# A three-layer field-interaction kernel on one core: the closing MLP in chunks of four units, its input moved by transfers, the last units in parts

## The chip, the core and the metric

The kernel runs on one core of a Trainium2 chip, which has five engines with queues of their own: TensorE (PE, matmuls, results in PSUM), VectorE (DVE), ScalarE (ACT), GpSimd (POOL, which here also issues the gathers) and SyncE (SP, which issues transfers). They meet only at semaphores. The metric is device time in microseconds (us), the median of the runs.

## The reference, cut to what matters

`e` is (512 samples, 16 fields, 256), gathered from 16 tables. A three-layer interaction and then an MLP (the "tower") follow:

```python
def _L0_rec_ref(x, Ws, bs):
    xk = x
    outs = []
    for i in range(n_layers):                       # 3 layers
        z = jnp.einsum('bfe,bge->bfge', x, xk).reshape(B_, F_ * F_, E_)
        z = jnp.swapaxes(z, 1, 2)
        z = jnp.einsum('bcl,oc->bol', z, Ws[i]) + bs[i][None, :, None]
        z = jax.nn.relu(z)
        z = jnp.sum(z, axis=-1)
        outs.append(z)
        xk = jnp.broadcast_to(z[:, :, None], (B_, F_, E_))
    return jnp.concatenate(outs, axis=1)
...
z = _L0_rec_ref(e, L0_rec_Ws, L0_rec_bs)            # (512, 48)
h = jnp.concatenate([z.reshape(z.shape[0], -1), dense_ctx], axis=1)
h = jnp.maximum(h @ W_top1 + b_top1, 0.0)           # 64 -> 512
h = jnp.maximum(h @ W_top2 + b_top2, 0.0)           # 512 -> 256
y = h @ W_top3
```

Layer 0 multiplies every pair of fields of a sample. Layers 1 and 2 multiply the fields with the sums of the layer before, so a sample goes through three dependent stages.

## The kernel before, in words

The 512 samples are 16 units (`NU`) of 32 samples, two halves each; all is float32. In each step n of a loop over units every engine has its part:

- GpSimd gathers the rows of unit n+2 (`gather`, four indirect transfers) and makes four of the eight rows of the 8x8 block of pair products of unit n (`multiply`, `POOL_ROWS`). Units 14 and 15 have six rows on GpSimd, unit 0 has none there.
- TensorE transposes `X` into `T` (`transpose`), contracts the pair products `PR` with the weights of layer 0 into `Y`, a half at a time (`contract`), makes `YD`, the fields times the weights of layers 1 and 2 (`layer_u`), and multiplies `zx` with a 0/1 matrix so that each sum lies in all 16 rows of its sample (`spread_rows`, into `ZB`).
- ScalarE copies `T` to `XT` (`fill`) and `YD` to `U` (`read_u`), squares (`square`), and takes the relu with a sum along the row of `Y` (`sum_y`) and of `prod` (`sum_prod`, eight of 256 columns in a stage).
- VectorE makes the other pair products (`products`: 8x8 leftover, 4x4, 2x2, 1x1 blocks), then `zx` (`spread_z`), and the outer product `prod` of `U` and the spread sums (`outer`). Step n treats stage n-2: layer 1 of unit n-2 (half (n-2, 0)) and layer 2 of unit n-3 (half (n-2, 1)).

The order on each engine is written out by hand. TensorE's steps run in a hardware loop from step 3 to 10, the others are unrolled. The tower goes in three chunks of 6, 6 and 4 units (`CHUNKS`). For each, `select` brings the sums from their 128-row layout (`zz`, `z2`) to rows of samples by matmuls with 0/1 matrices, ScalarE copies them to `H`, and two hidden layers (`HIDDEN1`, `HIDDEN2`) and the output follow; `MLP_STEPS` says in which step (11 to 15) each piece of chunk 0 runs. Chunk 1 and chunk 2 run behind the last unit. SP issues the loads of the weights at the start and one store at the end; between them it has nothing to do.

## Time and profile before

| | before |
|---|---|
| runs, us | 171.42, 171.43, 173.01 (median 171.43) |
| the profiled execution, its own time | 173.32 us |
| span in the profile | 171.5 us |
| busy: PE, DVE, ACT, POOL | 138.7, 144.9, 126.4, 121.3 us |
| share of the chain that ended last | PE 47%, ACT 20%, DVE 17%, no visible cause 8% |
| mean granted clock of TensorE | 0.98 |

The span is the time from the first to the last instruction of the profiled execution; the own time holds what lies around it as well. Busy shares are means over three different stretches: a start, a loop in which every step is alike, and an end. A stage is read by itself in the windows and in the order of time.

### The profile page before, as it was taken

Reading aid. Unit: us, or ns where it says so; the run is one execution under the profiler, and the core shown is the slowest. Engines: PE = TensorE matmul, PEld = TensorE weight load, DVE = VectorE, ACT = ScalarE, POOL = GpSimd, SP = SyncE. Lnnn points to the kernel's source line nnn. Section 1 sums busy time; section 2 is a strip of 40 time slices with the busy share of each in tenths; the row PEclk is TensorE's granted clock in tenths of the full one; section 3 lists DMA queues with packets and bytes.
Section 4 is the critical chain, followed back from the end, with each engine's and each line's share of the span. In section 5 each row is a group of like instructions: output and inputs, shape, how many; then the busy total and the mean of one; then the engine's idle time right before and its main releaser. Section 6 shows DMA issues by size and latency. Waiting matters only on the chain.

```text
span 171.5 us, 6453 instructions
## 1 busy us (share of the span) xinstructions
PE 138.7 (81%) x2728; PEld 93.5 (55%) x2728; DVE 144.9 (84%) x136; ACT 126.4 (74%) x441; POOL 121.3 (71%) x84
## 2 busy tenths in 40 slices
PE   0145998997979696979697979998989999966895
PEld 0123565655555555555555554847475967556863
DVE  3269977999999999999999999999999977494510
ACT  2020465586979797979797979898999998878241
POOL 1777989898989898988888888888888992000000
PEclk9999999999999999999999999999999999997869
DMA  2343653131313131313130303030303000000000
GB/s 57 91 122 97 183 153 96 34 92 36 96 31 94 31 92 31 92 32 94 31 92 29 94 25 101 24 108 15 111 17 109 4 0 6 4 2 4 0 0 0
DMA packets 5273, 9.98 MB, mean 58 GB/s; under 512 B 2179, under 2 KB 2947, under 8 KB 5252
## 3 DMA queue, kind: packets, MB, share of 16 engines
q0 software_dynamic: 3072, 8.39, 17.5%
q1 hardware_dynamic: 2036, 1.29, 2.6%
q8 instruction: 14, 0.23, 0.6%
q14 instruction: 7, 0.06, 0.1%
q10 hardware_dynamic: 144, 0.00, 0.0%
HBM read 9.68 MB, written 0.00 MB: 56 GB/s over the span
## 4 chain that ended last, share of the span: by engine, by line
PE 47%; ACT 20%; DVE 17%; issue 8%; POOL 4%; DMA 3%; DVEq 0%; ACTq 0%
PE Y L627 26%; DVE PR L311 11%; ACT prod L387 9%; ACT XT L357 8%; PE T L592 5%; POOL X L329 4%; PE ZB L648 4%; PE T L688 3%; DVE prod L503 3%; ACT Y L378 2%; PE Y L633 2%; DMA X<-in_table,idx 2%; PE YD L688 2%; PE YD L670 2%; PE YD L693 1%
## 5 line engine op out<-in xcount | busy, mean ns | idle before, releaser
L311 DVE TENSOR_TENSOR PR<-T,XT 128x1024 f32<-128x1024 f32 (+2 forms) x72 | 101.2, 1451 | 6.8 <-ACT XT L357 4.8
L329 POOL DMA_INDIRECT X<-in_table,idx x64 | 61.3, 958 | 20.8 <-issue 15.8
L627 PE MATMUL Y<-PR,w_sb 128*32 128x272 f32 x1024 | 65.7, 397 | 12.6 <-DVE PR L311 12.2
L387 ACT ACTIVATE prod<-prod,bias_sb 128x256 f32<-128x256 f32 x122 | 60.1, 497 | 4.6 <-DVE prod L503 4.6
L311 POOL TENSOR_TENSOR PR<-XT 128x2048 f32<-128x2048 f32 (+2 forms) x16 | 59.7, 3741 | 0.3
L627 PEld LDWEIGHTS Y<-PR,w_sb 128*32 128x32 f32 x1024 | 31.0, 110 | 35.2 <-issue 11.8
L503 DVE TENSOR_TENSOR prod<-U,ZB 128x2048 f32<-128x2048 f32 (+1 forms) x18 | 35.6, 1983 | 3.4 <-PE ZB L648 3.3
L592 PE MATMUL T<-ident_sb,X 128*128 128x128 f32 x128 | 21.7, 314 | 12.5 <-DMA X<-in_table,idx 12.5
L378 ACT ACTIVATE Y<-Y,bias 128x136 f32<-128x136 f32 x64 | 21.6, 337 | 13.9 <-PE Y L633 13.9
L357 ACT ACTIVATE XT<-T 128x1024 f32<-128x1024 f32 (+1 forms) x17 | 16.6, 975 | 18.3 <-PE T L592 13.4
L592 PEld LDWEIGHTS T<-ident_sb,X 128*128 128x128 f32 x128 | 17.5, 211 | 14.2 <-issue 10.0
L387 ACT ACTIVATION_READ_ACCUMULATOR prod<-prod,bias_sb 128x1 f32 x122 | 23.1, 190 | 0.0
L363 ACT ACTIVATE PR<-XT 128x1024 f32<-128x1024 f32 x16 | 16.9, 1056 | 0.0
L378 ACT ACTIVATION_READ_ACCUMULATOR Y<-Y,bias 128x1 f32 x64 | 12.7, 198 | 0.0
L633 PEld LDWEIGHTS Y<-minus_half,b0row_sb 1*32 1x32 f32 x256 | 4.9, 102 | 14.0 <-issue 14.0
L604 PE MATMUL YD<-XT,w2l_sb 128*32 128x64 f32 x512 | 11.1, 225 | 0.0
L604 PE MATMUL YD<-XT,w1l_sb 128*32 128x64 f32 x512 | 11.1, 228 | 0.0
L604 PEld LDWEIGHTS YD<-XT,w1l_sb 128*32 128x32 f32 x512 | 8.4, 113 | 2.2 <-issue 1.0
L648 PE MATMUL ZB<-zx,spread_sb 128*128 128x128 f32 (+1 forms) x32 | 7.7, 322 | 2.2 <-DVE zx L489 2.2
L604 PEld LDWEIGHTS YD<-XT,w2l_sb 128*32 128x32 f32 x512 | 9.2, 114 | 0.0
L633 PE MATMUL Y<-minus_half,b0row_sb 1*32 1x32 f32 x256 | 8.4, 202 | 0.0
L688 PE MATMUL T<-h,w_sb 128*128 128x192 f32 (+1 forms) x32 | 6.8, 372 | 0.0
(48 smaller groups left out, 69.9 us busy)
## 6 DMA issues: line engine op xcount, KB each, us to landing
X<-in_table,idx POOLq DMA_INDIRECT x64, 2.8
w_sb<-in_w SPq DMA_DIRECT2D x1, 512.0 KB
w_sb<-in_w SPq DMA_DIRECT2D x1, 224.0 KB
sel_sb<-in_sel SPq DMA_DIRECT2D x1, 128.0 KB
ident_sb<-in_ident SPq DMA_DIRECT2D x1, 64.0 KB, 2.2
w1l_sb<-in_w1l SPq DMA_DIRECT2D x1, 64.0 KB
w2l_sb<-in_w2l SPq DMA_DIRECT2D x1, 64.0 KB
w_sb<-in_w SPq DMA_DIRECT2D x1, 64.0 KB
```

Source lines behind the costliest of these rows:

```text
L311: return eng.tensor_tensor(pr, x0.broadcast_to(shape), x1.broadcast_to(shape), ALU.mult)
L329: pool.indirect_dma_start(out=X[:, n % NV, g, :], out_offset=None, in_=table, in_offset=bass.IndirectOffsetOnAxis(ap=idx[:, NT * n + g:NT ...
L357: act.activation(x, t, ACT.Copy).then_inc(xt_ready, len(qs))
L363: act.activation(pr[:, :, PAIRS:COLS], x.rearrange("q (n f) -> q n f", f=F), ACT.Square, scale=ROOT_HALF).then_inc(squared, 1)
L378: last = act.activation(y, y, ACT.Relu, bias=bias2[:], scale=2.0, accum_out=zz[:, n, k:k + 1])
L387: last = act.activation(q, q, ACT.Relu, bias=bias_sb[:, l + 1:l + 2], accum_out=to)
L503: dve.tensor_tensor(prod[:, s % 2, b0:b1, :, :], stage_u(s)[:, b0:b1, :].rearrange("q b (f x) -> q b f x", x=1) .broadcast_to([P, nb, F, F ...
L592: last = pe.transpose(T[:, v, h, c, :], X[:, v, 2 * h:2 * h + 2, :].rearrange("q g (e c) -> q c (g e)", c=NC) [:, c, :], ident_sb[:])
L604: last = pe.matmul(YD[TR * j:TR * j + TR, SB * F * l:SB * F * (l + 1)], w[:, c, :], XT[:, v, :, c, CB * F * j:CB * F * (j + 1)], start=c = ...
L627: pe.matmul(Y[TR * j:TR * j + TR, h, 0:YC], w0_sb[:, c, :], PR[:, v, h, c, CB * j:CB * (j + 1), :].rearrange("q b s -> q (b s)"), start=c ...
L633: last = pe.matmul(out_d[:, :, PAIRS:COLS], b0row_sb[:], minus_half[:].rearrange("q (b f) -> q b f", b=CB), start=False, stop=True)
L688: last = pe.matmul(to, w2_sb[:, q, c * P:(c + 1) * P], h1[:, q, cols], start=q == 0, stop=q == HC1 - 1)
```

## The change

- **Tower.** Chunks of four units (`PC`), so four chunks. Chunks 0 and 1 (`FLOW`) run in the loop, a part in each of steps 7 to 10 and 11 to 14: first hidden layer in two parts, second in two, the output with the last. TensorE has a second hardware loop for these eight steps. Chunks 2 and 3 run behind the last unit. Chunk 3 swaps the operands in the second layer, so that samples lie in rows, and VectorE makes the output from it.
- **Sums to rows by transfers.** `to_rows` takes the place of the selecting matmuls: for each chunk and each of the three layers SP issues eight transfers from `zz` or `z2` to `H`, from 16 rows to 16 rows, so 24 a chunk, 16 for the last one, whose third part is still selected by matmuls. `b_top1` is a row of `w1` now.
- **TensorE's order in a step.** The transposes of unit n+1 stand between the two halves of the contraction, and in a part-0 step the wait for the 24 transfers (`h_in`) stands behind the second half. ScalarE's `fill` stands ahead of `square`.
- **Start.** The products of unit 0 are signalled and contracted by halves; matmuls without use (`keep_busy`) stand ahead of and between the first transposes; GpSimd gathers first and multiplies from unit 2 on, so unit 1's 8x8 block is VectorE's.
- **End.** Spread and outer products of units 14 and 15 in parts (`PIECES`), three buffers of `prod` in place of two, two of the halves folded by adds on GpSimd (`FOLDS`) and reduced by VectorE, all rows of unit 15's 8x8 block on GpSimd, and `POOL_ROWS` of 5 in units 9 and 14.

```diff
+POOL_FIRST = 2
+POOL_ROWS = {9: 5, 14: 5, NU - 1: 8}
...
+ACT_SHARE = {(NU - 2, 0): 2, (NU - 1, 1): 2, (NU, 1): 2, (NU - 3, 1): 0, (NU - 2, 1): 0}
+FOLDS = [(NU - 3, 1), (NU - 2, 1)]
...
+PC = 4
+NK = NU // PC
+PW = PC * UB
+LAST = NK - 1
+FLOW = 2
+FIRST = 7
+
+LOOP = range(3, FIRST)
+TOWER_LOOP = range(FIRST, NU - 1)
...
+        def sums_of(k):
+
+            n0, n1 = PC * k, PC * (k + 1)
+            return zz[:, n0:n1, 0:SB], zz[:, n0 + 1:n1 + 1, SB:2 * SB], z2[:, n0:n1, :]
...
-            for k in range(len(CHUNKS)):
-                wait_sbuf(sp, (k, OUTPUT, 0))
-            sp.dma_start(out, y_sb[:]).then_inc(stored, 16)
-            sp.wait_ge(stored, 16)
+            sp.wait_ge(zeroed, 1)
+
+            def to_rows(k, l):
+
+                src = sums_of(k)[l]
+                for g in range(P // F):
+                    sp.dma_start(H[TR * l:TR * l + F, PW * k + SB * PC * g:PW * k + SB * PC * (g + 1)]
+                                 .rearrange("q (n b) -> q n b", b=SB), src[F * g:F * (g + 1), :, :])\
+                        .then_inc(h_in if k < LAST else h_last_in, 16)
+
+            for k in range(LAST):
+                wait_sums(sp, (PC * (k + 1), 1))
+                sp.wait_ge(z0_ready, 2 * PC * (k + 1))
+                for l in range(3):
+                    to_rows(k, l)
+            sp.wait_ge(z0_ready, 2 * NU)
+            to_rows(LAST, 0)
+            wait_sums(sp, (NU - 1, 0))
+            to_rows(LAST, 1)
+            sp.wait_ge(y_done, LAST)
+            sp.dma_start(out[:, 0:PW * LAST], y_sb[:, 0:PW * LAST]).then_inc(stored, 16)
+            sp.wait_ge(last_done, 1)
+            sp.dma_start(out[:, PW * LAST:B].rearrange("x (n y) -> (x n) y", y=1), y_last[:]).then_inc(stored, 16)
+            sp.wait_ge(stored, 32)
...
-            gather(1)
-            gather(2)
-            for n in range(1, NU):
+            for n in range(1, POOL_FIRST + 2):
+                gather(n)
...
+                pool.tensor_tensor(q[:, :, 0:P], q[:, :, 0:P], q[:, :, P:2 * P], ALU.add)\
...
+                if n >= 2:
+                    fill(n + 1)
+                read_between(n)
                 square(n)
...
+            sum_prod((NU - 4, 1), [0])
+            square(NU - 1)
+            read_behind(NU - 2)
+            read_u(NU - 2)
+            read_u(NU - 1, (0,))
+            sum_y(NU - 2, 0)
+            sum_prod((NU - 4, 1), [1])
+            sum_prod((NU - 3, 0), [0])
+            sum_y(NU - 2, 1)
+            sum_prod((NU - 3, 0), [1, 2, 3])
+            sum_prod((NU - 4, 1), [2])
+            sum_prod((NU - 2, 0))
+            sum_prod((NU - 4, 1), [3])
+            read_u(NU - 1, (1,))
+            relu_prod((NU - 2, 1))
+            sum_prod((NU - 1, 0))
+            read_hidden1(LAST - 1, 0)
+            read_hidden1(LAST - 1, 1)
+            sum_prod((NU - 1, 1))
+            sum_prod((NU, 1))
...
+            outer(NU - 2, [0], 0)
+            spread_z(NU - 2, 1)
+            spread_z(NU - 1, 0)
+            outer(NU - 2, [1], 1)
+            sum_prod((NU - 2, 0))
+            spread_z(NU - 1, 1)
+            outer(NU - 1, [0], 0)
+            outer(NU - 1, [0], 1)
+            outer(NU - 1, [1], 1)
+            sum_fold((NU - 3, 1))
+            sum_prod((NU - 1, 1))
+            sum_fold((NU - 2, 1))
+            sum_prod((NU, 1))
...
+                contract(n - 1, 1 - v, 0)
+                if isinstance(n, int) and n == 2:
+                    pe.wait_ge(spread_in, 16)
+                spread_rows(n - 2)
+                transpose(n + 1, 1 - v, r + v)
+                if part is not None and part >= 1:
+                    pe.wait_ge(u_read, n)
+                if part == 1:
+                    pe.wait_ge(h1_ready, 2 * k + 1)
+                    first_hidden(k, 1)
+                elif part in (2, 3):
+                    pe.wait_ge(h1_ready, 2 * k + 2)
+                    if part == 3:
+                        pe.wait_ge(h2_ready, 2 * k + 1)
+                    second_hidden(k, part - 2)
+                contract(n - 1, 1 - v, 1)
+                if part == 0:
+                    pe.wait_ge(weights_in, 16 * 7)
+                    pe.wait_ge(dense_in, 16)
+                    pe.wait_ge(h_in, 16 * 24 * (k + 1))
+                    pe.wait_ge(u_read, n)
+                    first_hidden(k, 0)
+                elif part == 1:
+                    pe.wait_ge(h1_ready, 2 * k + 2)
+                elif part == 2:
+                    pe.wait_ge(h2_ready, 2 * k + 1)
+                elif part == 3:
+                    pe.wait_ge(h2_ready, 2 * k + 2)
+                    outputs(k)
+                layer_u(n, v)
...
+            transpose(1, 1, 0, (0,))
+            keep_busy(ZB[:, 2 * P:3 * P], 4)
+            contract(0, 0, 0)
+            transpose(1, 1, 0, (1,))
+            layer_u(0, 0)
+            contract(0, 0, 1)
+            transpose(2, 0, 1)
+            layer_u(1, 1)
...
+            contract(NU - 1, last, 0, [(NU - 2, 0)])
+            contract(NU - 1, last, 1, [(NU - 2, 1), (NU - 1, 0)])
+            layer_u(NU - 1, last, (1,))
+            spread_rows(NU - 1, 1)
+            pe.wait_ge(h_in, 16 * 24 * LAST)
+            pe.wait_ge(y_done, LAST - 1)
+            for half in range(2):
+                first_hidden(LAST - 1, half)
+            pe.wait_ge(h1_ready, 2 * LAST)
+            second_hidden(LAST - 1, 0)
+            second_hidden(LAST - 1, 1)
+            pe.wait_ge(minus_half_ready, 2)
+            pe.matmul(last_psum, ones[:], b2row_sb[:], start=True, stop=False)
+            for half in STAGES:
+                if half[1] == 1 and half[0] > PC * LAST:
+                    wait_sums(pe, half)
+            select(selected_psum, sums_of(LAST)[2])
+            pe.wait_ge(h_last_in, 16 * 16)
+            pe.wait_ge(h_ready, 1)
+            for half in range(2):
+                first_hidden(LAST, half)
+            for q in range(HC1):
+                if q < 2:
+                    pe.wait_ge(h1_ready, 2 * LAST + 1 + q)
+                else:
+                    pe.wait_ge(h1_dve, q - 1)
+                tile = pe.matmul(last_psum, h1_of(LAST, q), w2_sb[:, q, :], start=False, stop=q == HC1 - 1)
+            tile.then_inc(hidden2, 1)
+            pe.wait_ge(h2_ready, 2 * LAST)
+            outputs(LAST - 1)
```

TensorE, in the steps in which a chunk of the tower begins. Before, a step of the unrolled part (step 12; the first layer from `H` stands behind the transposes and asks for nothing but a copy by ScalarE):

```order
L648 MATMUL ZB<-zx,spread_sb 128x128
L627 MATMUL Y<-PR,w_sb 32x272 x16
L633 MATMUL Y<-minus_half,b0row_sb 32x2x16 x4
L592 MATMUL T<-ident_sb,X 128x128 x8
L684 MATMUL YD<-H,w_sb 128x192 x2
L604 MATMUL YD<-XT,w1l_sb 32x64 x16
L604 MATMUL YD<-XT,w2l_sb 32x64 x16
L627 MATMUL Y<-PR,w_sb 32x272 x16
L633 MATMUL Y<-minus_half,b0row_sb 32x2x16 x4
L648 MATMUL ZB<-zx,spread_sb 128x128
```

After, part 0 of the second hardware loop (steps 7 and 11; the wait for the 24 transfers, `h_in`, stands at the ISA row of L758):

```order
L722 MATMUL Y<-PR,w_sb 32x272 x16
L728 MATMUL Y<-minus_half,b0row_sb 32x2x16 x4
L805 ISA
L758 ISA
L758 MATMUL YD<-H,w_sb 128x128 x2
L701 REGISTER_ALU
L707 MATMUL YD<-XT,w1l_sb 32x64 x16
L707 MATMUL YD<-XT,w2l_sb 32x64 x16
L714 REGISTER_ALU
L196 ISA
L722 MATMUL Y<-PR,w_sb 32x272 x16
L728 MATMUL Y<-minus_half,b0row_sb 32x2x16 x4
```

The contraction's second half comes before the first layer, and behind the layer stand `layer_u` and the next step's contraction and spread.

SP's queue. Before, from the last load to the store:

```order
L293 DMA H<-in_dense 16x512
L296 DMA out<-y_sb 1x512
```

After, at the same place:

```order
L300 DMA H<-in_dense 17x512
L307 DMA H<-zz 16x4x4 x16
L307 DMA H<-z 16x16 x8
L307 DMA H<-zz 16x4x4 x16
L307 DMA H<-z 16x16 x8
L307 DMA H<-zz 16x4x4 x16
L307 DMA H<-z 16x16 x8
L307 DMA H<-zz 16x4x4 x16
L321 DMA out<-y_sb 1x384
L323 DMA out<-y_last 128x1
```

Between the loads and the store stand 88 transfers.

TensorE, behind the last unit. Before (`T<-H` is chunk 1's first layer, the L670 rows are chunk 2's selection):

```order
L627 MATMUL Y<-PR,w_sb 32x272 x16
L633 MATMUL Y<-minus_half,b0row_sb 32x2x16 x4
L684 MATMUL T<-H,w_sb 128x192 x4
L648 MATMUL ZB<-zx,spread_sb 128x128
L670 MATMUL YD<-zz,sel_sb 32x8x2 x8
L670 MATMUL YD<-zz,sel_sb 32x6x2 x8
L670 MATMUL YD<-z,sel_sb 32x4x2 x8
L688 MATMUL T<-h,w_sb 128x192 x4
L648 MATMUL Y<-zx,spread_sb 128x64
L688 MATMUL T<-h,w_sb 128x192 x4
```

After (`YD<-H` and `T<-H` at L758 are chunk 2's first layer, `T<-zx` at L744 is the spread of the last stage, L751 the last chunk's selection):

```order
L728 MATMUL Y<-minus_half,b0row_sb 32x2x16 x4
L707 MATMUL T<-XT,w2l_sb 32x64 x16
L744 MATMUL ZB<-zx,spread_sb 128x96
L758 MATMUL YD<-H,w_sb 128x128 x2
L758 MATMUL T<-H,w_sb 128x128 x2
L744 MATMUL T<-zx,spread_sb 128x64
L765 MATMUL T<-h,w_sb 128x128 x8
L859 MATMUL T<-b2row_sb,ones 128x256
L751 MATMUL Y<-z,sel_sb 32x16 x8
L758 MATMUL Y<-H,w_sb 128x128 x2
```

The spread of the last stage stands behind a first layer in both, and in the new order that layer's input is brought by transfers.

## Rows read from the trace of the kernel before

**Rows 1.** Busy time in a stretch; columns: us, PE, PEld, DVE, ACT, POOL, PEclk, DMA, GB/s

```profile
85.00:102.00 17.00, 14.24 (x308) 9.03 (x308) 17.00 (x13) 15.15 (x55) 14.85 (x10) 1.00 0.21 62
```

**Rows 2.** Timeline of VectorE in one step; start us, us, engine, line, operation

```profile
87.55 0.28 DVE L489 TENSOR_TENSOR zx<-zz,ZB 128x128 f32<-128x128 f32 x1
...
87.74 2.28 DVE L311 TENSOR_TENSOR PR<-T,XT 128x2048 f32<-128x2048 f32 x1
...
89.94 2.28 DVE L503 TENSOR_TENSOR prod<-U,ZB 128x2048 f32<-128x2048 f32 x1
...
92.14 4.01 DVE L311 TENSOR_TENSOR PR<-T,XT 128x1024 f32<-128x1024 f32 x3
...
96.07 0.28 DVE L489 TENSOR_TENSOR zx<-zz,ZB 128x128 f32<-128x128 f32 x1
```

**Rows 3.** Timeline of the same step on ScalarE, GpSimd and TensorE

```profile
84.25 0.50 ACT L387 ACTIVATE prod<-prod,bias_sb 128x256 f32<-128x256 f32 x1
...
88.16 3.74 POOL L311 TENSOR_TENSOR PR<-XT 128x2048 f32<-128x2048 f32 x1
...
88.19 0.26 ACT L369 ACTIVATE U<-YD 128x128 f32<-128x128 f32 x1
...
88.34 0.33 ACT L378 ACTIVATE Y<-Y,bias 128x136 f32<-128x136 f32 x1
...
88.37 2.04 PE L627 MATMUL Y<-PR,w_sb 128*32 128x272 f32 x32
...
89.05 1.06 ACT L363 ACTIVATE PR<-XT 128x1024 f32<-128x1024 f32 x1
...
90.53 1.23 PE L592 MATMUL T<-ident_sb,X 128*128 128x128 f32 x8
...
92.17 0.74 PE L604 MATMUL YD<-XT,w2l_sb 128*32 128x64 f32 x32
...
94.09 2.04 PE L627 MATMUL Y<-PR,w_sb 128*32 128x272 f32 x32 [1.18 <-DVE PR L311]
```

**Rows 4.** Timeline of SP's queue: issues of transfers

```profile
18.13 0.33 SPq L292 DMA_DIRECT2D sel_sb<-in_sel  x1
...
18.50 0.44 SPq L292 DMA_DIRECT2D w_sb<-in_w  x1
...
20.88 0.43 SPq L293 DMA_DIRECT2D H<-in_dense  x1
...
169.97 0.26 SPq L296 DMA_DIRECT2D out<-y_sb  x1
```

**Rows 5.** Transfers by size; last column median us to landing

```profile
ids_sb<-in_ids SPq DMA_DIRECT2D x1, 32.0 KB, 1.8
...
H<-in_dense SPq DMA_DIRECT2D x1, 32.0 KB, 4.8
```

**Rows 6.** Timeline of the start, TensorE and VectorE

```profile
8.14 1.10 PE L592 MATMUL T<-ident_sb,X 128*128 128x128 f32 x4 [8.14 <-DMA X<-in_table,idx]
...
9.98 14.73 DVE L311 TENSOR_TENSOR PR<-T,XT 128x1024 f32<-128x1024 f32 x12 [4.76 <-ACT XT L357]
...
26.70 2.29 DVE L311 TENSOR_TENSOR PR<-T,XT 128x2048 f32<-128x2048 f32 x1 [1.99 <-issue]
```

**Rows 7.** Windows of 1 us, TensorE alone: busy, granted clock, DMA share, GB/s

```profile
154.00:155.00 1.00, 0.00 (x0) 1.00 0.00 0
...
157.00:158.00 1.00, 1.00 (x5) 0.50 0.06 16
...
160.00:161.00 1.00, 1.00 (x8) 0.99 0.00 0
```

**Rows 8.** Timeline: two groups of the first hidden layer on TensorE

```profile
117.10 0.82 PE L684 MATMUL YD<-H,w_sb 112*128 112x192 f32 x4
...
163.30 1.12 PE L684 MATMUL Y<-H,w_sb 112*128 112x128 f32 x4 [0.36 <-ACT H L395]
```

**Rows 9.** Timeline: VectorE comes to the last unit

```profile
135.42 2.73 DVE L311 TENSOR_TENSOR PR<-T,XT 128x512 f32<-128x512 f32 x4
```

More of the change, by code:

```diff
@@ L19 @@
 NV = 2
+NPR = 3
 EH = 64
@@ L104, in build, with act_share @@
+def act_share(half):
+    return ACT_SHARE.get(half, SB)
 def build(nc, table, ids, vocab, ident, mask_g, spread, sel, w0, w1l, w2l, b0row, bias,
-          w1, b1, w2, b2, w3, dense, out):
+          w1, w2, b2, w3, b2row, w3row, dense, out):
     ctx = ExitStack()
@@ L449, in _ @@
+            read_output(LAST - 1)
         @block.vector
@@ L697, in _, with select @@
-            pe.wait_ge(ident_in, 16)
+                    pe.wait_ge(prod_ready, outer_done((NU - 1, 0), 0))
+                elif s == NU - 1:
+                    pe.wait_ge(prod_ready, outer_done((s - 1, part)))
+                elif s >= 1 and part != 0:
+                    pe.wait_ge(prod_ready, outer_done((s - 1, min(s - 1, 1))))
+                pe.matmul(zb_of(s, part)[:, b0:b1, :], spread_sb[:], zx[:, b0:b1, :], start=True, stop=True)\
+                    .then_inc(zb_ready, 1)
+            def select(to, src):
+                to = to.rearrange("q (g n b) -> q g n b", n=PC, b=SB)
+                for g in range(P // F):
+                    last = pe.matmul(to[:, g, :, :], sel_sb[:, g, :], src, start=True, stop=True)
+                last.then_inc(selected, 1)
@@ new lines, in outputs, with keep_busy @@
+            def outputs(k):
+                w = k if isinstance(k, int) else 0
+                for q in range(HC2):
+                    last = pe.matmul(output_psum(w), w3_sb[:, q:q + 1], h2[:, q, :], start=q == 0,
+                                     stop=q == HC2 - 1)
+                last.then_inc(output, 1)
+            def keep_busy(to, count):
+                for _ in range(count):
+                    pe.matmul(to, ident_sb[:], ident_sb[:], start=True, stop=True)
+            pe.wait_ge(ident_in, 16)
@@ L736, in _ @@
-            contract(NU - 1, last, 1)
-            for done in MLP_STEPS[NU - 1]:
-                wait_sbuf(pe, done)
-            pe.wait_ge(u_read, NU)
-            for c in range(HC1):
-                tower((1, HIDDEN1, c))
-            spread_rows(NU - 1)
-            n0 = CHUNKS[2][0]
-            select(2, 0, n0, NU)
-            select(2, 1, n0, NU - 1)
-            select(2, 2, n0, NU - 2)
-            tower((1, HIDDEN2, 0))
-            spread_rows(NU)
-            tower((1, HIDDEN2, 1))
@@ L750, in _ @@
[L750 to L758 removed]
+            pe.matmul(mask_g_ps, ident_sb[:], mask_g_sb[:], start=True, stop=True).then_inc(mask_ready, 1)
+            transpose(1, 1, 0, (0,))
```

567 lines of the change are left out of this document (268 added, 299 removed).

## The prediction, made before the changed kernel ran

> **What bounds the kernel now.** I read the busy time in stretches first. Between 85 and 102 us VectorE works for all 17.00 us of the 17 [rows 1], ScalarE for 15.15 and TensorE for 14.24. Then I read one step of the unit loop in order of time. VectorE writes the spread sums `zx` at 87.55 and again at 96.07 [rows 2], so a step is 8.52 us, and its instructions stand end to end: nothing another engine does in the middle of the run can shorten it. A step starts with the leftover 8x8 products, 2.2 us ahead of `zx`: at 85.35 in these rows. I write s for that moment and count from it. The outer product into `prod` begins at s+4.6 and ends at s+6.9. In the same step ScalarE ends its eight sums of `prod` at 88.19 after 3.94 us [rows 3]; TensorE contracts a half in 2.2 us (88.37 to 90.53), transposes in 1.2 and makes the two `YD` groups in 1.2 (up to 92.91), then waits 1.18 us for VectorE. GpSimd has its products done at 91.9, 2.2 us before TensorE's contraction at 94.09 asks for them. Last I read the end: VectorE comes to the last unit (15) at 135.4 [rows 9], and the span ends at 171.5, so 36.1 us are the tail. There nothing is full: it is a chain of single steps across engines. So a change gains in the tail or at the start, and in the loop it can only do harm, unless it takes VectorE's work.
>
> **Start.** Unit 1's 8x8 products go wholly to VectorE. That adds one product of 2048 elements, 2.2 us (start to start, 87.74 to 89.94 [rows 2]). VectorE worked from 9.98 for 14.73 us and then stood idle 1.99 before 26.70 [rows 6]; now it works until 24.7 + 2.2 = 26.9, and the wait is gone, since the contraction by halves lets unit 2's transposes run some 2 us earlier. The matmuls that keep TensorE busy may take the first transposes from 1.10 us for four [rows 6] to the loop's rate of 1.2 for eight [rows 3]: up to 0.5 us earlier. Sum of the start: between -0.3 and +0.2, taken as 0.
>
> **Loop, what is only moved.** The transposes stand ahead of the second half's contraction now: `XT` comes 2 us sooner, which a full VectorE can't use. Unit 9 takes one more row to GpSimd, and unit 14 one fewer than before; one of the eight rows is a quarter of such a product's 2.2 us, 0.55 us off and 0.55 us back: 0. The tower's evacuations are one of 256 columns or less in a step, some 0.45 us by the 0.5 us of a sum of 256 [rows 3]; ScalarE goes from 7.6 to 8.0 us in a step of 8.52, so it stays hidden. TensorE's tower matmuls cost at most eight records of 128 columns, 1.1 us at the full clock (0.82 us for four of 192 [rows 8]), and its 7.1 us in a step (half of 14.24 [rows 1]) and 1.1 are also under 8.52. Covers are thin, but they hold.
>
> **Loop, what is new: the transfers.** The sums of a chunk are no longer selected by matmuls; SP issues 24 transfers, and TensorE's queue waits for all of them in step 7 and in step 11, behind the contraction of the second half. What is queued behind that wait: the first hidden layer, `layer_u` and, in step 8 (12), the contraction and `spread_rows`, whose result VectorE needs for its outer product. When do they land?
> - The last sum that they need is that of stage 4, done in step 6 behind an outer product that ends at 6.9: eight sums of 3.94 us end at 10.9, which is s+2.4 of step 7.
> - SP's issues stand one every 0.476 us where they are queued (18.50 to 20.88 for five) and each is 0.43 us long, for tensors of 128 rows and for the 16 rows of `dense` alike [rows 4]. From s+2.6 the 24th begins 23 x 0.476 = 10.9 us later, at s+13.5.
> - A transfer of 32 KB landed 1.8 us after its issue [rows 5]; with 1.9: s+15.4.
> TensorE is at the wait at s+6.3 (the spread behind `zx` ends at s+2.9, then 1.2 for the transposes and 2.2 for the second half), so it stands idle 9.1 us. Its clock falls in such a gap: it was idle at 154 to 155, and at 157 the granted clock was 0.50, that is 1.2 GHz, and back at full at 160 [rows 7]. At that level a column takes about twice as long (four records of 128 columns in 1.12 us against four of 192 in 0.82 [rows 8]). So from s+15.4: first hidden 1.1, `YD` 1.9 (1.2 up to doubled), the contraction 2.2 and 0.6 of it slow, the spread 0.4: s+21.6. VectorE would have begun that outer product at 8.5 + 4.6 = s+13.1. It loses 8.5 us, and after that the order has slack again. Two chunks in the loop: **+17.0 us**.
>
> The Trainium skill, "DMA: Bandwidth & Descriptors", section "Issuing engines are not separate DMA queues", says that the time a sequencer takes to start a transfer is usually small beside the transfer. The row here says 0.43 us beside 1.8. By the rule the wait would be over at about s+4.6 and cost nothing; by the row it costs the 17 us. The same page's rules for authors say to put many small transfers together, which speaks against this change.
>
> **Tail.** T is the start of unit 15 on VectorE, 135.4 + 17.0 in the new kernel. The chunk of units 8 to 11 needs half (12,1), and its fourth sum stands behind 13 other sums of 0.49 us, a square of 1.06, three pairs of 0.7 for `Y` [rows 3] and three small copies: 10.9 us of ScalarE from about T-0.2, T+10.7. SP then issues 24 for that chunk and 16 for the last one: the 24th begins at 10.9 + 10.9 = 21.8 and has landed at 23.7, the 40th at 29.5 and 31.4. TensorE waits for the 24 ahead of `spread_rows(NU)`: 2.2 us of hidden layer at the low clock, spread, outer product, sums and select end near T+30, so the 40th transfer is later and decides. From the last chunk's first hidden layer to the end the kernel before takes 8.2 us (163.30 [rows 8] to 171.5); one output product is gone and one more store is there, and I take 7. T+38.4 against 36.1: **+2.3**.
>
> What the tail gains (outer products in parts, folds on GpSimd, VectorE's leftover products of unit 15 gone) is real, some 10 us, and lies under the transfers.
>
> **Sum.** 0 + 0 + 17.0 + 2.3 = 19.3, so the span goes from 171.5 to 190.8. The profiled execution took 173.32, 1.9 more than the median of the runs, 171.43; its own time would be 192.6 and the median about **190.5**.
>
> **Rivals.**
> *The issues are shorter.* A first issue after a wait takes 0.33 (18.13), the single-row one 0.26 [rows 4]. With 0.37 from one to the next the 24 land at s+13.0, VectorE loses 6.1 twice and the tail ends at T+34.2: +10.3, 182. With 0.30 it is 4.5 twice, and a tail of 32.8: 177. For it: these transfers are 1 KB. Against: `dense`, also of 16 rows, took 0.43.
> *The transfers are as good as free (faster).* If 24 issues took 2 us together, they would land before TensorE asks at s+6.3. Then no stall, and the tail shows its gain: sums of (15,0) at T+14.6, outer product 16.9, sums 18.3, select and copy 19.2, the last 6 or 7 us: T+25.5, so 161. It decides below 0.19 us from issue to issue. Against it stand the issues in the trace [rows 4], none under 0.26.
> *The two cancel.* At about 0.25 us an issue, stalls of 3 us twice are paid back by a tail 6 us shorter: 171 to 172.
> *Worse landing.* `dense` landed 4.8 us after its issue behind large weights [rows 5]; gathers share the engines with the new transfers. Three us more per chunk give 9 in all: 199.
>
> **How the numbers follow.** The forecast (185 to 197) has 0.54: the issue rate is the best-shown number of the sum. Shorter issues (174.5 to 185) 0.26, free transfers 0.12, cancelling 0.04, beyond 197 0.04. The range 174.5 to 197 leaves out 2 in 10. About 1% is what a measurement of this kernel can tell from no change: faster 0.12, same 0.04, slower 0.84.
>
> **What would show it.** SPq rows of H<-zz, one every 0.47 us in four blocks; a wait of TensorE for that DMA of 9 us in steps 7 and 11 with the clock at 0.5 after it; VectorE idle 8 us before `prod` twice and full otherwise; the last chunk's hidden layer released by the transfer. I am wrong if these issues take another time than those in the trace before, or if TensorE reaches the wait much later than s+6.3.

## Result and the profile after

The changed kernel takes 219.15 us (median of 10 runs, 218.46 to 220.67) against 172.15 for the kernel before (10 runs, 171.39 to 173.03): a ratio of 1.274, 95% interval 1.269 to 1.279. Medians, ranges and ratios, here and below, leave out the few executions that ran over 1.5% longer at a lower granted clock. The forecast was 190.5 with a range of 174.5 to 197. The sign, the places and the mechanism are as forecast; the size is not: the span is 218.4 where the sum said 190.8, and 27.6 us are missing from it.

SyncE's part of the timeline after (start, duration, engine and line, operation, count) answers to [rows 4]. The transfers to rows stand in blocks of 24, 24 and 40, then come the two stores:

```profile
74.30 10.30 SPq L307 DMA_DIRECT2D H<-zz  x16
84.65 5.02 SPq L307 DMA_DIRECT2D H<-z  x8
...
177.12 10.93 SPq L307 DMA_DIRECT2D H<-zz  x16
188.09 5.02 SPq L307 DMA_DIRECT2D H<-z  x8
193.15 10.22 SPq L307 DMA_DIRECT2D H<-zz  x16
209.99 0.27 SPq L321 DMA_DIRECT2D out<-y_sb  x1
210.31 0.36 SPq L323 DMA_DIRECT2D out<-y_last  x1
```

The first issue is where it was expected: step 7 starts at s = 71.7 and the first issue is at 74.30, s+2.6. But from there one comes every 0.64 us (the first 16 take 10.35 in all, 84.65 less 74.30: 0.647 each), not every 0.476. The last of the 24 ends at 89.67 (84.65 + 5.02), and not at s+13.9 = 85.6.

TensorE's timeline in the same step. Its last work before the wait is the bias row of the second half; the first hidden layer (L758) is what waits for the rows:

```profile
74.66 1.23 PE L694 MATMUL T<-ident_sb,X 128*128 128x128 f32 x8
75.82 2.04 PE L722 MATMUL Y<-PR,w_sb 128*32 128x272 f32 x32
77.79 0.26 PE L728 MATMUL Y<-minus_half,b0row_sb 1*32 1x32 f32 x8
91.36 1.21 PE L758 MATMUL YD<-H,w_sb 113*128 x4 [13.31 <-DMA H<-z]
92.51 1.08 PE L707 MATMUL YD<-XT,w1l_sb 128*32 128x64 f32 x32
...
94.22 2.63 PE L722 MATMUL Y<-PR,w_sb 128*32 128x272 f32 x32
```

TensorE is at the wait at 78.05, s+6.3 as forecast, and stands idle for 13.31 us, not 9.1. What follows is slow: four matmuls of 128 columns take 1.21 us here and 0.61 in the next step, a `YD` group 1.08 instead of 0.65. The windows say why (their columns: the stretch, its length, busy time and instructions of each engine, the granted clock, the DMA engines' share and GB/s):

```profile
72.00:78.00 6.00, 5.88 (x90) 3.56 (x90) 6.00 (x4) 5.17 (x17) 5.36 (x3) 1.00 0.18 46
78.00:91.00 13.00, 0.06 (x8) 0.00 (x0) 6.91 (x6) 4.75 (x20) 9.46 (x7) 0.65 0.30 73
91.00:94.00 3.00, 2.64 (x60) 2.42 (x64) 0.00 (x0) 0.00 (x0) 0.00 (x0) 0.50 0.03 5
94.00:97.00 3.00, 3.00 (x60) 1.47 (x49) 0.00 (x0) 0.55 (x2) 0.00 (x0) 0.75 0.00 0
97.00:100.00 3.00, 3.00 (x44) 2.38 (x42) 2.31 (x2) 2.31 (x7) 0.00 (x0) 1.00 0.02 5
```

The granted clock is 1.00 (2.4 GHz) while TensorE works, 0.50 (1.2 GHz) when it starts again behind the idle stretch, and 1.00 from 97 on, as in [rows 7].

VectorE's timeline, which answers to [rows 2]: the outer product of step 8 should follow the 8x8 products at s+13.1, and comes at s+26.0.

```profile
82.43 0.28 DVE L581 TENSOR_TENSOR zx<-zz,ZB 128x128 f32<-128x128 f32 x1
82.62 2.28 DVE L338 TENSOR_TENSOR PR<-T,XT 128x2048 f32<-128x2048 f32 x1
97.69 2.29 DVE L597 TENSOR_TENSOR prod<-U,ZB 128x2048 f32<-128x2048 f32 x1 [12.79 <-PE ZB L744]
```

The view of waits names the same three places for each engine: TensorE for the rows, GpSimd and VectorE for TensorE (engine, line and what it waited for: us in total, times, longest).

```profile
PE YD L758 <- DMA H<-z: 41.9, 3, 14.7
POOL PR L338 <- PE Y L728: 29.8, 4, 12.2
...
DVE prod L597 <- PE ZB L744: 26.8, 3, 13.5
```

TensorE's third wait is in the tail. Unit 15 starts on VectorE at T = 166.5, against 135.42 [rows 9]. The tail on TensorE:

```profile
194.30 1.22 PE L758 MATMUL YD<-H,w_sb 113*128 113x128 f32 x4 [14.73 <-DMA H<-z]
...
204.59 1.15 PE L758 MATMUL Y<-H,w_sb 113*128 113x128 f32 x4 [2.39 <-DMA H<-zz]
```

and SyncE's last wait, after and (below it, from the kernel before) where the outputs went out as rows:

```profile
SPq L88 <- DMA out<-y_last: 7.3, 1, 7.3
```

```profile
SPq L107 <- DMA out<-y_sb: 0.9, 1, 0.9
```

The 40th transfer lands at 204.59 and VectorE is done at 209.61. Then the last store, 128 rows of 4 bytes from the column `y_last`, is issued at 210.31 and has landed only at the span's end.

Last the start. VectorE waits 2.88 us ahead of unit 1's products:

```profile
11.80 3.62 PE L779 MATMUL ZB<-ident_sb 128*128 128x128 f32 x16
...
16.39 1.33 PE L779 MATMUL ZB<-ident_sb 128*128 128x128 f32 x8
17.66 2.04 PE L722 MATMUL Y<-PR,w_sb 128*32 128x272 f32 x32
...
19.82 0.75 PE L694 MATMUL T<-ident_sb,X 128*128 128x128 f32 x4
...
21.23 10.55 DVE L338 TENSOR_TENSOR PR<-T,XT 128x4096 f32<-128x4096 f32 x5 [2.88 <-ACT XT L403]
```

The filling matmuls (L779) and contraction 0 stand ahead of the second half of unit 1's transposes, which come at 19.82. VectorE then needs them for its first product of 4096 elements. The first `zx`, that of step 2, stands at 31.70, against 28.91 before.

### The profile page after: what moved, and what is told of

The parts are those of the page before. It is cut to its first block, busy times and chain, and to the rows that moved or that the text cites. A ratio compares the mean times of both kernels' runs of the same rounds, so it can differ in the third digit from the quotient of the medians.

```text
span 218.4 us, 6379 instructions
## 1 busy us (share of the span) xinstructions
PE 146.7 (67%) x2634; PEld 102.0 (47%) x2634; DVE 146.6 (67%) x141; ACT 122.9 (56%) x427; POOL 127.4 (58%) x88
## 4 chain that ended last, share of the span: by engine, by line
PE 31%; SPq 23%; ACT 11%; issue 3%; DVE 3%; DMA 3%; DVEq 0%
SPq L307 23%; PE Y L722 15%; ACT prod L442 8%; PE YD L707 3%; ACT Y L430 3%; DVE PR L338 3%; PE T L694 2%; PE ZB L744 2%; PE YD L765 2%; PE YD L758 2%; DMA H<-z 2%; PE Y L728 2%; PE T L873 1%; DMA H<-zz 1%; PE Y L758 1%
## 5 line engine op out<-in xcount | busy, mean ns | idle before, releaser
L338 DVE TENSOR_TENSOR PR<-T,XT 128x1024 f32<-128x1024 f32 (+5 forms) x70 | 102.2, 1506 | 7.0 <-ACT XT L403 7.0
L338 POOL TENSOR_TENSOR PR<-XT 128x2048 f32<-128x2048 f32 (+1 forms) x15 | 57.8, 3856 | 30.6 <-PE Y L728 29.8
L722 PE MATMUL Y<-PR,w_sb 128*32 128x272 f32 x1024 | 68.0, 405 | 10.4 <-DVE PR L338 9.8
L442 ACT ACTIVATE prod<-prod,bias_sb 128x256 f32<-128x256 f32 x114 | 56.2, 500 | 0.5 <-DVE prod L597 0.4
L597 DVE TENSOR_TENSOR prod<-U,ZB 128x2048 f32<-128x2048 f32 (+2 forms) x18 | 33.9, 1895 | 26.8 <-PE ZB L744 26.8
L758 PE MATMUL YD<-H,w_sb 113*128 (+1 forms) x24 | 5.9, 392 | 41.9 <-DMA H<-z 41.9
L758 PEld LDWEIGHTS YD<-H,w_sb 113*128 113x128 f32 x24 | 4.8, 281 | 42.2 <-issue 27.4
L455 ACT ACTIVATE h<-YD 128x256 f32<-128x256 f32 x5 | 1.9, 382 | 37.3 <-PE YD L707 23.8
L597 DVE TENSOR_TENSOR prod<-U,T 128x1024 f32<-128x1024 f32 (+1 forms) x3 | 3.1, 1044 | 14.5 <-PE T L744 14.2
L779 PE MATMUL ZB<-ident_sb 128*128 128x128 f32 x44 | 9.2, 394 | 3.1 <-DMA ident_sb<-in_ident 3.1
```

The source lines that it names most:

```text
L338: return eng.tensor_tensor(pr, x0.broadcast_to(shape), x1.broadcast_to(shape), ALU.mult)
L442: last = act.activation(q, q, ACT.Relu, bias=bias_sb[:, l + 1:l + 2], accum_out=sum_to(half)[:, b:b + 1])
L597: dve.tensor_tensor(prod[:, s % NPR, b0:b1, :, :], stage_u(s)[:, b0:b1, :].rearrange("q b (f x) -> q b f x", x=1) .broadcast_to([P, nb, F, ...
L722: pe.matmul(Y[TR * j:TR * j + TR, h, 0:YC], w0_sb[:, c, :], PR[:, v, h, c, CB * j:CB * (j + 1), :].rearrange("q b s -> q (b s)"), start=c ...
L758: last = pe.matmul(hidden1_psum(w, half)[:, c, :], w1_sb[:, at:at + P], H[:, columns(k)], start=True, stop=True)
```

## Experiments

Theory A: an issue from SBUF to SBUF takes SyncE longer than those from HBM in [rows 4], so 24 of them hold TensorE 13 us. Rivals: B, the short runs of the pieces make it dear; C, the rows that change from source to destination; D, the transfers disturb the gathers and the loop; E, the order of the loop, the chunks or GpSimd's share hold the loop up, and the waits for rows only lie above that.

**1. What an issue costs, by kind.** In the kernel after, each group of eight transfers of chunks 0 to 2 is replaced by one kind, to tiles that nobody reads, so this kernel leaves the tower's input out. Seven of the nine kinds (the comments are mine; the other two are 16 rows of 1 KB from SBUF and from HBM):

```diff
+                lambda g: (scratch0[F * g:F * (g + 1), 0:16], w2[F * g:F * (g + 1), 0, 0:16]),   # from HBM, 16 rows of 64 B
+                lambda g: (scratch1[F * g:F * (g + 1), 0:16], copied[F * g:F * (g + 1), 0:16]),  # from SBUF, same rows
+                lambda g: (scratch2[0:F, 16 * g:16 * (g + 1)], copied[0:F, 0:16]),               # all to rows 0 to 15
+                lambda g: (scratch3[:, 16 * g:16 * (g + 1)], copied[:, 0:16]),                   # from SBUF, 128 rows
+                lambda g: (scratch4[:, 16 * g:16 * (g + 1)], w2[:, 0, 0:16]),                    # from HBM, 128 rows
+                lambda g: (scratch5[g:g + 1, 0:256], copied[g:g + 1, 0:256]),                    # from SBUF, 1 row of 1 KB
+                lambda g: (scratch6[g:g + 1, 0:256], w2[g:g + 1, 0, 0:256]),                     # from HBM, 1 row of 1 KB
...
```

> The changed kernel, with the 24 transfers of chunks 0, 1 and 2 put to nine other kinds, eight of each, with destinations that nobody reads (so the tower's input of these chunks is left out). In the changed kernel one issue follows the other after 0.64 us, where the loads of weights before took 0.476. Theory A (SBUF at both ends makes an issue dearer): the kinds from SBUF to SBUF take 0.62 to 0.65 each, whatever their size, and the same shapes from HBM 0.43 to 0.48. Theory B (the many short runs make it dearer, 64 of 16 bytes in a transfer): all kinds here have one run a row, so those with 16 rows take 0.47 or less, from SBUF too. Theory C (partition shift between source and destination): here no kind shifts rows, so all take 0.47. The single-row kinds should be the cheapest, 0.26 to 0.35.

Measured, 214.4 us in one run. SyncE's timeline, a row for eight issues of a kind (`scratch<-in_w` is from HBM, `scratch<-copied` from SBUF):

```profile
72.64 3.56 SPq L324 DMA_DIRECT2D scratch<-in_w  x8
76.25 5.05 SPq L324 DMA_DIRECT2D scratch<-copied  x8
81.34 5.03 SPq L324 DMA_DIRECT2D scratch<-copied  x8
...
120.29 5.04 SPq L324 DMA_DIRECT2D scratch<-copied  x8
125.37 3.99 SPq L324 DMA_DIRECT2D scratch<-in_w  x8
129.40 4.99 SPq L324 DMA_DIRECT2D scratch<-copied  x8
175.05 2.31 SPq L324 DMA_DIRECT2D scratch<-in_w  x8
```

From HBM the 16 rows of 64 bytes cost 0.45 us each (3.61 from 72.64 to 76.25, for 8), from SBUF 0.64, with the same rows and the same run length. Whether there are 16 rows, 128, or one of 1 KB changes nothing from SBUF (0.62 to 0.64), and much from HBM (0.45, 0.50, 0.29). With 16 rows of 1 KB it is 0.68 from SBUF and 0.48 from HBM. B and C fall, A holds. I had missed in three details: the single row is cheap from HBM alone, 128 rows from HBM cost 0.50 and not up to 0.48, and 16 KB from SBUF cost a little more than the rest. The price that I took, 0.476, was right for the queued loads of [rows 4]; they all came from HBM.

**2. The transfers without anybody who waits.** The kernel before, with 88 such transfers from SBUF to SBUF sent at the same sums into a tile that nobody reads:

```diff
+            for k in range(4):
+                sp.wait_ge(z0_ready, 2 * min(4 * (k + 1), NU))
+                if k < 3:
+                    sp.wait_ge(act_summed, act_done(4 * (k + 1), 1))
+                for l in range(3 if k < 3 else 2):
+                    for g in range(P // F):
+                        sp.dma_start(scratch[TR * l:TR * l + F, P * k + F * g:P * k + F * (g + 1)]
...
+                                     [:, :, 0:SB]).then_inc(aside, 16)
+            sp.wait_ge(aside, 16 * 88)
```

> The kernel before, with the same 88 small transfers issued by SP at about the same moments (behind the sums of units 4, 8, 12 and 16), to a buffer that nobody reads; the computation is whole, and only the store at the end waits until they are done. Theory W (the cost is TensorE's wait for the transfers, nothing else): the loop keeps its 8.52 us a step and the chunks in it cost nothing; only the end grows, since the last 40 issues at 0.64 us start some 10 us ahead of the end of the tower: plus 5 to 15 us at the end, none in the loop. Rival C (the small transfers crowd the DMA engines, the gathers come late, or the engines' access to SBUF slows): steps in the loop grow beyond 8.6 us after 76 us.

Measured: 172.4 us (172.1 to 173.0, 9 runs), 1.001 times the kernel before (0.998 to 1.004). SyncE issued 88 transfers, some 56 us of issues at 0.64 each, in the 96 us from 71.47 on, and the time did not move:

```profile
71.47 95.78 SPq L304 DMA_DIRECT2D scratch<-copied  x88
```

D falls. Here the transfers cost nothing by themselves; what costs is waiting for them. The 5 to 15 us that I had expected at the end did not come, since the last issue ended at 167.25 and the store was issued at 169.15, when the output was there.

**3. Fewer of them behind the last sum.** The transfers of layers 0 and 1 go as soon as their own sums are there, and 8 of the 24 are left behind the last:

```diff
-                wait_sums(sp, (PC * (k + 1), 1))
-                sp.wait_ge(z0_ready, 2 * PC * (k + 1))
-                for l in range(3):
-                    to_rows(k, l)
+                sp.wait_ge(z0_ready, 2 * PC * (k + 1))
+                to_rows(k, 0)
+                wait_sums(sp, (PC * (k + 1) - 1, 0))
+                to_rows(k, 1)
+                wait_sums(sp, (PC * (k + 1), 1))
+                to_rows(k, 2)
```

> The changed kernel with one thing moved: SP sends the rows of layer 0 as soon as they are there, then those of layer 1, and waits for the sums of layer 2 only ahead of its own eight transfers, in chunks 0, 1 and 2. If the wait is the number of issues behind the last sum times 0.64 us, then 8 issues (5.0 us) and a landing of 2.3 replace 24 (15.4) and the same landing: TensorE's wait in steps 7 and 11 falls from 13.3 and 14 us to 3 or 4, VectorE's from 12.8 and 13.5 to 0 to 3, the wait in the tail by up to 10 as well: 219 goes to 185 to 192. If a transfer itself lands late, not its issue, the waits fall by less than 5 each and the time stays above 205.

Measured: 187.68 us (187.34 to 188.09), 1.090 times before (1.084 to 1.096). TensorE's three waits for rows fall from 41.9 us to 11.2, and VectorE's two in the loop to 3.5 and 3.3:

```profile
PE YD L760 <- DMA H<-z: 11.2, 3, 4.1
```

The wait goes with the number of issues behind the last sum, and 31 of the 47 us lost come back with the same 88 transfers in the kernel. Up to 2.7 of the 31 can be the start, which lay that much earlier in this profile with nothing edited there (experiment 7).

**4. The same pieces in six issues.** Each layer's sums of a chunk go to HBM in one transfer (128 rows of 64 bytes) and come back in one (16 rows of 8 pieces):

```diff
+                for l in ls:
+                    sp.dma_start(bounce[3 * k + l].rearrange("p (n b) -> p n b", b=SB), sums_of(k)[l]) ...
+                sp.wait_ge(bounced, mid[0])
+                for l in ls:
+                    sp.dma_start(H[TR * l:TR * l + F, columns(k)].rearrange("q (g w) -> q g w", g=P // F),
+                                 bounce[3 * k + l].rearrange("(g f) w -> f g w", f=F)) ...
```

> Kernel after, with the same 16 by 64 byte pieces brought to the same places of H in fewer issues: each layer's sums of a chunk go to HBM in one transfer of 128 rows of 64 bytes, and come back in one transfer of 16 rows of 8 pieces of 64 bytes: 6 issues for a chunk and 2 waits for landing, where there were 24 issues and one. Theory (the count of issues is the price, not the rows or the bytes): 3 issues of about 0.5, 2 to landing, 3 of about 0.5 and 2 again land the rows 7 to 8 us after the first issue, where it was 17: TensorE waits 3 to 4 us in each chunk instead of 13 to 14, chunk 3's layer 1 lands by about 4.5 after its sum: 190 to 200 us. Rival (each row and piece costs, however they are grouped): over 212 us.

Measured: 195.71 us (195.45 to 197.39), 1.142 times before (1.136 to 1.148). SyncE and TensorE of this kernel in step 7:

```profile
71.67 1.25 SPq L309 DMA_DIRECT2D bounce<-zz  x2
72.96 0.63 SPq L309 DMA_DIRECT2D bounce<-z  x1
78.44 1.29 SPq L314 DMA_DIRECT2D H<-bounce  x3
```

```profile
81.38 1.22 PE L764 MATMUL YD<-H,w_sb 113*128 x4 [5.95 <-DMA H<-bounce]
```

Six issues bring the rows in 9.7 us from the first issue (71.67 to 81.38), where 24 took 17.1 (74.30 to 91.36), with the same pieces. So it is the count of issues, not of pieces. TensorE's wait is 5.95 (7.83 and 6.75 in the other two places) and not the 3 to 4 that I expected: the way to HBM took 4.9 us to land behind its last issue (73.59 to 78.44), more than twice the 2 that I had put in. The issues to HBM also show which end makes them dear: they start 0.64 apart (1.29 from 71.67 to 72.96, for two), as from SBUF to SBUF, and the way back from HBM takes 1.29 for three. The source in SBUF is enough.

**5. Matmuls instead of transfers.** The kernel after, with the sums selected by TensorE as before and all else of the change kept. The tower's loop on TensorE is written out as well:

```diff
-            with nc.tensor.Fori(0, len(TOWER_LOOP) // PC) as i:
+            for i in range(len(TOWER_LOOP) // PC):
...
+                if part == 0:
+                    pe.wait_ge(weights_in, 16 * 7)
+                    pe.wait_ge(act_summed, 2 * PC * k + 2 * PC + 1)
+                    pe.wait_ge(z0_ready, 2 * PC * k + 2 * PC)
+                    for l in range(3):
+                        select(k, l)
...
-                    pe.wait_ge(h_in, 16 * 24 * (k + 1))
+                    pe.wait_ge(h_ready, k + 1)
```

> Kernel after, with the way of the sums to rows taken back and all else kept: in the first step of a chunk TensorE selects them (24 matmuls of 16 columns) behind the transposes, ScalarE copies the 96 rows to H in one operation, and SyncE sends nothing in the loop or at the end but the output. [...] Theory (the issues of 88 transfers cost the loop its two waits of 13 to 14 us, and the end its wait of 11): no wait for rows is left; what stays is the start (+3) and the last store (+6): 177 to 184 us. Rival (the new order of the tower, the chunks of four units or GpSimd's share is what holds the loop up): waits of another kind take their place and the time stays over 190 us.

Measured: 175.11 us (174.50 to 176.12), 1.017 times before (1.011 to 1.024), and the control beside it, the loop written out and nothing else:

> Kernel after with its tower loop on TensorE written out (two passes of four steps), nothing else: the control for the kernel with selecting matmuls. Theory: the same waits of 12 to 15 us for rows, 217 to 221 us. Rival (the loop's jump or its instructions' loading costs time): over 1 us apart, with idle stretches at the loop's turn.

219.61 us in one run, TensorE's wait for rows 43.2 us in 3: the loop's form makes no difference that this run shows. Matmuls in place of the transfers take away 44.0 us, and no wait of another kind takes their place. E falls. 175.1 is under the 177 to 184 that I expected; I had not counted the tail's gain (experiment 8), which would account for it.

**6. The last outputs as a row.** One matmul with the identity turns `y_last` into a row, ScalarE copies it, and the store is one row of 512 bytes:

```diff
-            sp.dma_start(out[:, PW * LAST:B].rearrange("x (n y) -> (x n) y", y=1), y_last[:]) ...
+            sp.dma_start(out[:, PW * LAST:B], y_sb[:, PW * LAST:B]).then_inc(stored, 16)
...
+            pe.wait_ge(last_done, 1)
+            pe.matmul(y_row_psum, y_last[:], ident_sb[:], start=True, stop=True).then_inc(output, 1)
```

> Kernel after, with the last 128 outputs turned from a column into a row by one matmul with the identity, copied by ScalarE and stored as one row of 512 bytes instead of 128 rows of 4 bytes. Theory (128 rows of 4 bytes make the last store land 7.3 us after its issue): landing falls to 1 to 2 us, the two steps added cost 0.7 to 1: 213 to 215.5 us, 4 to 6 less than the kernel after. Rival (the store is late for what lies ahead of it, or is as slow for a row): 218 to 220 us.

Measured: 211.73 us (211.53 to 213.29), 1.231 times before (1.224 to 1.237), 7.4 less than the kernel after and less than the 213 to 215.5 that I expected. The last wait and the steps in front of it:

```profile
SPq L88 <- DMA out<-y_sb: 0.8, 1, 0.8
```

```profile
207.59 0.38 PE L881 MATMUL T<-ident_sb,y_last 128*1 128x128 f32 x2
207.63 0.27 ACT L466 ACTIVATE y_sb<-T 1x128 f32<-1x128 f32 x1 [3.06 <-PE T L775]
...
208.30 0.24 SPq L324 DMA_DIRECT2D out<-y_sb  x1
```

The wait falls by 6.5 us, from 7.3 to 0.8. From VectorE's end to the last issue it takes 0.8 us with the two added steps (207.53 to 208.30) and took 0.7 without (209.61 to 210.31, behind the other store's issue), so they cost next to nothing on the chain. That explains 6.4 of the 7.4. In this profile step 2's `zx` also stood 1.3 us earlier (30.38) with nothing edited there, and the rest can't be laid to the edit.

**7. The start.** The kernel after without the second and third group of filling matmuls:

```diff
             transpose(0, 0, 0)
-            keep_busy(ZB[:, 2 * P:3 * P], 8)
...
             transpose(1, 1, 0, (0,))
-            keep_busy(ZB[:, 2 * P:3 * P], 4)
             contract(0, 0, 0)
```

> The changed kernel without the second and third group of matmuls that only keep TensorE busy (8 and 4 of them); the first group of ten stays. They took 3.62 and 1.33 us in the trace, the first of them at the low clock, and unit 1's first transposes began at 15.5 only. Theory K: they are what makes the start later than before (VectorE idle 2.88 us before unit 1, then all 2.8 us later than before): without them unit 1's XT is ready by 19 us, the idle time is gone and the time falls by 2 to 3 us, 216 to 217. Rival: the cause is that unit 1's second transposes stand behind the first contraction, which needs VectorE's half anyway: the idle time falls by less than 1 us.

Measured: 219.47 us (219.12 to 220.42), 1.276 times before (1.268 to 1.283). In the profile VectorE's wait is 1.18 us instead of 2.88, and step 2's `zx` comes at 29.92 instead of 31.70, but the total is unchanged:

```profile
19.46 10.55 DVE L338 TENSOR_TENSOR PR<-T,XT 128x4096 f32<-128x4096 f32 x5 [1.18 <-ACT XT L403]
```

The 1.8 us can't be laid to the edit. Six other kernels here keep the start of the kernel after, and their `zx` of step 2 lies anywhere from 28.98 to 31.67: experiment 5 has 31.67, 6 and the loop's control 30.38, 3 has 29.02, 1 has 29.00, 4 has 28.98. In the last three VectorE waits 0.2 us at most ahead of unit 1. The rows of experiment 3:

```profile
11.42 1.95 PE L781 MATMUL ZB<-ident_sb 128*128 128x128 f32 x16
10.04 19.06 DVE L340 TENSOR_TENSOR PR<-T,XT 128x1024 f32<-128x1024 f32 x13 [4.53 <-ACT XT L405]
29.02 0.21 DVE L583 TENSOR_TENSOR zx<-zz,ZB 128x64 f32<-128x64 f32 x1
```

The same 16 records of filling matmuls take 3.62 us in the kernel after and 1.95 here. The windows from 11 to 14 us, of the kernel after and (below it) of experiment 3, differ in the granted clock:

```profile
11.00:14.00 3.00, 3.00 (x15) 3.00 (x16) 3.00 (x3) 1.65 (x2) 2.39 (x3) 0.50 0.46 127
```

```profile
11.00:14.00 3.00, 3.00 (x27) 3.00 (x28) 3.00 (x4) 1.66 (x2) 2.32 (x3) 1.00 0.50 141
```

So what the start costs hangs on TensorE's clock: 0.1 us where 2.4 GHz was granted through the start, up to 2.8 where it was 1.2 GHz. In the kernel after TensorE had worked for 2.31 of the 3 us from 5 to 8 and 0.87 of those from 8 to 11, in experiment 3 for 2.82 and 1.26. Why the clock fell in some executions and not in others stays open. Without the filling matmuls it fell too (0.50 in this experiment and in 8 and 9, from 11 to 14).

The start's 1.8 us are gone at the end because the last stretch was slower: from the 40th landing (202.41) the span takes 14.9 us and not 13.8, and the last chunk's eight matmuls behind the hidden layer take 3.62 us instead of 2.75, at a granted clock of 0.66 from 200 to 210 against 0.77.

**8. All three edits together**, 5, 6 and 7:

> The three edits together: rows by selecting matmuls, the last outputs as a row, and none of the filling matmuls ahead of unit 1's transposes and contraction 0. Theory: the parts add, 177 to 184 less 5 for the store and 0 to 2 for the start: 171 to 178 us, the kernel before within 3%. Rival (the rest of the change, late spreading and GpSimd's share from unit 2, is a gain that the waits hid): under 169 us. Rival (it is a loss that they hid): over 180 us.

Measured: 167.95 us (two runs, 167.09 and 168.81), 0.975 times before (0.967 to 0.983). This is under the 171 to 178 that I expected and where I had put a rival: the rest of the change is a gain that the waits hid. SyncE sends nothing but the output behind the start, and on VectorE no wait of the tail is over 3 us, where the kernel before had 3.6 for a spread, 3.1 and 2.3 for hidden layers.

```profile
155.61 1.21 DVE L591 TENSOR_TENSOR prod<-U,T 128x1024 f32<-128x1024 f32 x1
...
160.77 0.49 DVE L673 TENSOR_SCALAR h<-YD 128x128 f32<-128x128 f32 x2 [2.71 <-PE YD L755]
```

The last outer product stands at 155.61 with no wait, where the kernel before waited 3.59 us and the kernel after 13.65. Unit 15 starts at 138.2 and the span ends at 165.3: a tail of 27.1 us against 36.1.

**9. The start again.** As 8, with both halves of unit 1's transposes ahead of contraction 0:

```diff
-            transpose(1, 1, 0, (0,))
-            contract(0, 0, 0)
-            transpose(1, 1, 0, (1,))
+            transpose(1, 1, 0)
+            contract(0, 0, 0)
```

> The kernel with all three edits, and both halves of unit 1's transposes ahead of contraction 0 of unit 0's first half, as in the kernel before. Theory (the start's lost 3 us were the filling matmuls and the second half queued behind the contraction): VectorE starts unit 1 0.7 to 1.4 us sooner, and the time falls by about as much: 167 to 169.5 us. Rival (the chain from the start is held elsewhere, by the gathers of unit 1): no change from 169.5 us.

Measured: 167.56 us (167.46 to 169.88), 0.978 times before (0.973 to 0.983). `zx` of step 2 stands at 28.71, 1.2 us earlier than in 8, with the granted clock at 0.50 from 11 to 14 in both. So at the low clock the order of the start counts, by these two profiles. But the spans of the two profiles are 165.7 and 165.3, and by `zx` of step 14 the lead is gone (132.38 against 131.82). The medians differ by 0.4 us with ranges that overlap, so between 8 and 9 nothing is decided; that the time fell into my 167 to 169.5 bears out nothing, since 8 has it as well. TensorE waits more for the gathers here (8.2 us in 9 against 5.2 in 8), which speaks for the rival: from an earlier start the loop runs into the gathers. Both versions lie some 2 to 3% below the kernel before, with intervals that stay below 1.

## Why the prediction was wrong

Its sum, term by term, from the traces (spans; T is the start of unit 15 on VectorE):

| term | forecast | measured |
|---|---|---|
| start | 0 | +2.8 (0.1 at the full clock) |
| loop, what is only moved | 0 | about +2.0 |
| loss of VectorE in each of two chunks | 8.5 | 12.8 and 13.5 |
| T | 152.4 | 166.5 |
| rows of the last chunk landed | T+31.4 | T+38.1 |
| from there to the end | 7.0 | 13.8 |
| span | 190.8 | 218.4 |

**The issue rate: the step that failed.** I wrote "SP's issues stand one every 0.476 us where they are queued" and called it the best-shown number of the sum. It was, for transfers from HBM. No row of the trace before showed one with SBUF at both ends, so this was an operation that the trace did not show, and it needed bounds on both sides. I gave only the lower one (0.30 to 0.37) a chance and 0.04 to anything dearer. With 0.64 the sum comes right: 23 times 0.164 is 3.8, and 0.4 for a landing of 2.3 and not 1.9, so TensorE's 9.1 becomes 13.3, and it was 13.31. In the second chunk the issues again cost 3.8, and the landing took the 1.9 that I had put in. In the tail 39 times 0.164 is 6.4, and the rows came 6.7 late. So of the 27.6 us the issue rate explains 14.0: 7.6 of the 9.3 missing in the loop and 6.4 of the 6.7 in the tail. Experiment 1 shows the price, 3 and 4 that the count behind the last sum sets the wait, 5 that without the transfers no such wait is left.

**A smaller term of the same sum.** I had the first issue at s+2.6 in both chunks. In step 11 it stands at s+3.8 (s = 118.8, the issue at 122.58), since ScalarE began the eight sums 1.2 us later in the step (118.52, s-0.3, against 70.19, s-1.5), behind what it and TensorE now do for the chunk before. I read this from the order of the trace and did not test it. I had called that work hidden. It was for VectorE, but SyncE waits for these sums. That is 1.2 of the loop's 9.3.

**The last store.** "one more store is there, and I take 7" put the new store at the price of the old. The old wrote rows of `y_sb` and landed in 0.9 us; the new one writes 128 rows of 4 bytes and lands in 7.3. That is 6.4 of the 6.8 us missing behind the last landing, and experiment 6 shows it.

**The start.** I took it as 0, with TensorE kept busy by the filling matmuls. At the full clock that is right: `zx` of step 2 comes at 28.98 to 29.02 in experiments 1, 3 and 4, against 28.91 before. In the profile of the kernel after TensorE was granted 1.2 GHz from 11 to 17 us all the same. The filling matmuls and the transposes among them took longer, which pushed back contraction 0 (17.66, against 14.96 in experiment 3) and the second half of unit 1's transposes, which had come to stand behind it; the wait that I let vanish was 2.88 us, and `zx` came 2.8 late. Nowhere had I asked what this order costs at the low clock. What set the clock is open.

**The loop's moves.** I had them at 0. Without a wait for rows (experiment 8) T still comes 2.8 us late with 1.0 of it from the start, so some 1.7 are lost in the loop; 0.58 of it is one wait for ScalarE's sums in step 3, and 0.25 and 0.46 are idle time ahead of `zx` in steps 12 and 14. I have not traced what these wait for, nor the rest.

**What was right.** The course of step 7: first issue at s+2.6, TensorE at the wait at s+6.3, VectorE ready at s+13.1, and 6.3 us from landing to VectorE's release (91.36 to 97.69), where I had added up 6.2 with the low clock in it. That only the waiting costs: experiment 2. And that the tail's gain "is real, some 10 us, and lies under the transfers": freed of them, and with the last outputs stored as a row, the tail is 27.1 us and not 36.1 (experiment 8); the start and loop take 2.8 of these 9.0, and 6.2 us of span are left. A slip in the sum: 171.43 + 19.3 is 190.7, not 190.5; it changes nothing.

**The rivals.** "Shorter issues" (0.26), "the two cancel" (0.04) and "free transfers" (0.12) had the direction wrong: they needed 0.37, 0.25 and 0.19 us an issue or less, and these took 0.64; no queued issue here goes below 0.29. "Worse landing" was right in direction, and wrong in its reason: the last transfer lands 2.3 us after its issue began (89.08 to 91.36), near the 1.9 taken, and 1.9 in the second chunk (137.27 to 139.17). The Trainium skill, "DMA: Bandwidth & Descriptors", section "Issuing engines are not separate DMA queues", has the issue as usually small beside the transfer. For 24 small ones this trace says otherwise: 15.4 us of issues and 2.3 of landing. The same page, section "Rules for kernel authors", advises to put small transfers together, and the trace agrees: six issues instead of 24 brought 23.4 us back (experiment 4), up to 2.7 of them from the start.

## What to carry to other kernels

A price of a transfer holds for its two ends: before taking an issue rate from a trace, ask whether the row has the same memories as source and destination, and if not, bound it above as well as below. Where a chain ends in small transfers, count the issues that stand behind its last input, because these set the wait and the rest is free; send what is ready early, put pieces together, or let an idle engine do the move. A column of single numbers was dear to store here (7.3 us against 0.8): turn it into a row first. And before a difference of one or two us is laid to an edit, compare the same stretch in kernels that lack the edit: the start moved by 2.7 us between kernels that share it.
